# A decoder layer on one core: the softmax division on VectorE, steps of the static order moved, and cross-attention values by query tile in halves

### What does this kernel compute?

```python
def _L0_attn_ref(x, Wv, bv, Wo, bo):
    p = jnp.einsum('bsd,ed->bse', x, Wv) + bv
    p = p.reshape(b, s, h, dk).transpose(0, 2, 1, 3)
    q = k = v = p
    scores = jnp.einsum('bhqd,bhkd->bhqk', q, k) / math.sqrt(dk)
    attn = jax.nn.softmax(scores, axis=-1)
    out = jnp.einsum('bhqk,bhkd->bhqd', attn, v)
    out = out.reshape(b, s, h * dk)
    return jnp.einsum('bsd,ed->bse', out, Wo) + bo

def _L0_xattn_ref(memory, query, b, seq_len):
    k_mem, v_mem = jnp.split(memory, 2, axis=2)
    Q = _split_heads(query, NUM_HEADS) * dh ** (-0.5)
    Kh, Vh = _split_heads(k_mem, NUM_HEADS), _split_heads(v_mem, NUM_HEADS)
    logits = jnp.einsum('bhqd,bhkd->bhqk', Q, Kh) + b
    valid = (jnp.arange(S)[None, :] < seq_len[:, 0:1]).astype(jnp.float32)
    logits = logits + MASK_VALUE * (1.0 - valid)[:, None, None, :]
    weights = jax.nn.softmax(logits, axis=-1)
    out = jnp.einsum('bhqk,bhkd->bhqd', weights, Vh)
...
    x = x + _L0_attn_ref(_layernorm(x, axis=-1), L0_attn_Wv, L0_attn_bv, L0_attn_Wo, L0_attn_bo)
    x = x + _L0_xattn_ref(ctx_2048, _layernorm(x, axis=-1), L0_xattn_b, itok_Bx1_68_817)
    x = x + _L0_ffn_ref(_layernorm(x, axis=-1), L0_ffn_w_gate, L0_ffn_w_up, L0_ffn_w_down)
```

### What does the change do?

The multiplication by the reciprocal (`divide`) moves from GpSimd to VectorE. GpSimd's sums become four separate steps per group in slots 9, 12 and 17. In cross attention, groups 0 to 2, the second denominator and what follows it move one slot back. Statistics and scaling of the next sequence's first norm move from the slots between the attentions into the self attention; the projection and the feed-forward start one slot later. The value step is made in two halves of two heads each; in self-attention group 0 and cross groups 2 and 3 the first half is two slots earlier. Cross values use the self attention's form: 128 queries to a product, with the query tile (not the head) in the output's partitions; the denominators and the final addition follow that order.

```diff
-OUT_AT = 33
-PROJ_AT = 14
-FIRST_FFN = 19
+PROJ_AT = 15
+FIRST_FFN = 20
...
-    return OUT_AT + (k if g < 2 else k // 2)
+    return 33 + k if g < 2 else 32 + k // 2
...
-                    put(at + HG * kt + HG - 1 + LAG, AFTER, ("values", b, x, g, kt))
+                    early = 2 if (x, g) in ((SA, 0), (CA, 2), (CA, 3)) else 0
+                    put(at + HG * kt + HG - 1 + LAG - early, AFTER, ("values", b, x, g, kt, 0))
+                    put(at + HG * kt + HG - 1 + LAG, AFTER, ("values", b, x, g, kt, 1))
                 put(at + 18, AFTER, ("evacuate", b, x, g))
+                put(at + 9, AFTER, ("sums", b, x, g, 1, 0))
+                put(at + 12, AFTER, ("sums", b, x, g, 1, 2))
+                put(at + 17, AFTER, ("sums", b, x, g, 3, 0), ("sums", b, x, g, 3, 2))
+                late = 1 if x == CA and g < G - 1 else 0
                 put(at + 19, AFTER, ("denom", b, x, g, 0))
-                put(at + 22, AFTER, ("denom", b, x, g, 1))
-                put(at + 23, AFTER, ("den_copy", b, x, g))
+                put(at + 22 + late, AFTER, ("denom", b, x, g, 1))
+                put(at + 23 + late, AFTER, ("den_copy", b, x, g))
                 if x == SA:
                     for q in range(T):
-                        put(at + 26 + q // 2, OTHER, ("divide", b, g, q))
-                    put(at + 29, OTHER, ("fold", b, g))
+                        put(at + 25 + q, OTHER, ("divide", b, g, q))
+                    put(at + 30, OTHER, ("fold", b, g))
...
             for t in range(T):
-                put(mid_slot(b, 2 + 2 * t), OTHER, ("stats", 1, b + 1, t))
-            put(mid_slot(b, 9), OTHER, ("rstd", 1, b + 1, (0, 1, 2, 3)))
+                put(sa_slot(b, 44 + t), OTHER, ("stats", 1, b + 1, t))
+            put(sa_slot(b, 48), OTHER, ("rstd", 1, b + 1, (0, 1, 2, 3)))
             for t in range(T):
-                put(mid_slot(b, 11 + 3 * t), OTHER, ("scale", 1, b + 1, t))
+                put(sa_slot(b, 51 + 3 * t), OTHER, ("scale", 1, b + 1, t))
...
         at = ca_slot(b, UNITS * 3 + 29)
-        for half in (0, 1):
-            put(at + 2 * half, OTHER, ("stats", 3, b, 2 * half), ("stats", 3, b, 2 * half + 1),
-                ("rstd", 3, b, (2 * half, 2 * half + 1)))
+        for t, later in enumerate((0, 1, 10, 14)):
+            put(at + later, OTHER, ("stats", 3, b, t))
+        put(at + 1, OTHER, ("rstd", 3, b, (0, 1)))
+        put(at + 14, OTHER, ("rstd", 3, b, (2, 3)))
...
-                    pe.wait_ge(exp_done, UNITS * u + HG * (kt + 1))
-                    for j in range(HG):
-                        if x_ == CA:
-                            last = nc.tensor.matmul(attn[DH * j:DH * (j + 1), :], head_values(x_, kt, g, j),
-                                                    probs[:, kt, j, :], start=kt == 0, stop=kt == T - 1)
-                        else:
...
+                    pe.wait_ge(exp_done, UNITS * u + HG * kt + 2 * (half + 1))
+                    for j in (2 * half, 2 * half + 1):
...
+                        for i in range(T):
+                            last = nc.tensor.matmul(attn[DH * i:DH * (i + 1), P * j:P * (j + 1)],
+                                                    head_values(x_, kt, g, j),
+                                                    probs[:, kt, j, P * i:P * (i + 1)],
...
-                        summed = probs[:, slot, i, :] if x_ == CA else probs[:, slot, :, P * i:P * (i + 1)]
+                        summed = probs[:, slot, :, P * i:P * (i + 1)]
...
+                    if q == T - 1:
+                        u = use(b, SA, g)
+                        dve.wait_ge(inverted, T * (G * b + g + 1))
+                        dve.wait_ge(attn_out, u + 1)
+                        need(dve, div_used, u)
+                        nc.vector.tensor_tensor(attn_div[:], attn_raw[:, g % 2, :], den[:], ALU.mult).then_inc(div_done, 1)
...
-                elif kind == "values" and step[4] % 2:
-                    _, b, x_, g, kt = step
+                elif kind == "sums":
+                    _, b, x_, g, kt, j = step
                     pool.wait_ge(values_done, T * use(b, x_, g) + kt + 1)
-                    for j in (0, 2):
-                        nc.gpsimd.tensor_tensor(probs[:, kt, j:j + 2], probs[:, kt - 1, j:j + 2],
-                                                probs[:, kt, j:j + 2], ALU.add).then_inc(sums, 1)
-                elif kind == "divide" and step[3] == T - 1:
...
-                    nc.gpsimd.tensor_tensor(attn_div[:], attn_raw[:, g % 2, :], den[:], ALU.mult).then_inc(div_done, 1)
+                    nc.gpsimd.tensor_tensor(probs[:, kt, j:j + 2], probs[:, kt - 1, j:j + 2],
+                                            probs[:, kt, j:j + 2], ALU.add).then_inc(sums, 1)
...
-                    nc.gpsimd.tensor_tensor(res2[:, :, P * g:P * (g + 1)], res1[:, :, P * g:P * (g + 1)],
-                                            attn_div[:].rearrange("p (t e) -> p t e", t=T),
+                    nc.gpsimd.tensor_tensor(res2[:, :, P * g:P * (g + 1)].rearrange("p t (j d) -> p t j d", j=HG),
+                                            res1[:, :, P * g:P * (g + 1)].rearrange("p t (j d) -> p t j d", j=HG),
+                                            attn_div[:].rearrange("p (j t d) -> p t j d", j=HG, t=T),
                                             ALU.add).then_inc(div_used, 1)
```

More of the change, by code:

```diff
@@ L157, in layout @@
                 else:
-                    put(at + 25, OTHER, ("back_d", b, g))
-                    put(at + 26, OTHER, ("back_r", b, g), ("back_o", b, g))
-                    put(at + 27, OTHER, ("back_add", b, g))
+                    put(at + 25 + late, OTHER, ("back_d", b, g))
+                    put(at + 26 + late, OTHER, ("back_r", b, g), ("back_o", b, g))
+                    put(at + 27 + late, OTHER, ("back_add", b, g))
         if b > 0:
@@ L189, in layout @@
                 put(at + KD, OTHER, ("proj_add", b + 1, t))
-                put(at + KD + 1, OTHER, ("proj_t", b + 1, t))
-                put(at + KD + 2, UNIT, ("proj_lo", b + 1, t))
+                put(at + KD + 2, OTHER, ("proj_t", b + 1, t))
+                put(at + KD + 4, UNIT, ("proj_lo", b + 1, t))
             for g in range(G):
-                at = max(PROJ_AT + KD * T + 3, UNITS * (g + 1) + 1)
+                at = max(PROJ_AT + KD * T + 4, UNITS * (g + 1) + 1)
                 put(ca_slot(b, at), AFTER, ("stack_proj", b + 1, g))
         at = ca_slot(b, UNITS * 3 + 29)
-        for half in (0, 1):
-            put(at + 2 * half, OTHER, ("stats", 3, b, 2 * half), ("stats", 3, b, 2 * half + 1),
-                ("rstd", 3, b, (2 * half, 2 * half + 1)))
+        for t, later in enumerate((0, 1, 10, 14)):
+            put(at + later, OTHER, ("stats", 3, b, t))
+        put(at + 1, OTHER, ("rstd", 3, b, (0, 1)))
+        put(at + 14, OTHER, ("rstd", 3, b, (2, 3)))
         for t in (0, 1):
-            put(at + 2 + t, OTHER, ("scale", 3, b, t))
-            put(at + 4 + t, OTHER, ("norm", 3, b, t))
-            put(at + 5 + t, OTHER, ("norm_lo", 3, b, t))
+            put(at + 3 + t, OTHER, ("scale", 3, b, t))
+            put(at + 5 + t, OTHER, ("norm", 3, b, t))
+            put(at + 6 + t, OTHER, ("norm_lo", 3, b, t))
     for c in range(MH):
@@ L645, in do @@
                 elif kind == "values":
-                    _, b, x_, g, kt = step
+                    _, b, x_, g, kt, half = step
                     u = use(b, x_, g)
-                    if kt == 0:
+                    if kt == 0 and half == 0:
                         need(pe, attn_out, u)
@@ L651, in do @@
                             pe.wait_ge(v_in, 16 * (b + 1))
-                    pe.wait_ge(exp_done, UNITS * u + HG * (kt + 1))
-                    for j in range(HG):
-                        if x_ == CA:
-                            last = nc.tensor.matmul(attn[DH * j:DH * (j + 1), :], head_values(x_, kt, g, j),
-                                                    probs[:, kt, j, :], start=kt == 0, stop=kt == T - 1)
-                        else:
[L660 to L666, removed]
+                    pe.wait_ge(exp_done, UNITS * u + HG * kt + 2 * (half + 1))
[4 more added lines that the diff above has]
+                                                    probs[:, kt, j, P * i:P * (i + 1)],
+                                                    start=kt == 0 and j == 0, stop=kt == T - 1 and j == HG - 1,
+                                                    skip_group_check=True)
+                    if half == 1:
+                        last.then_inc(values_done, 1)
                 elif kind == "denom":
```

### What did one profiled run look like?

The page is one execution under the profiler, slowest core; times in us unless marked ns, Lnnn a source line. Parts: engine busy times, 40 slices in busy tenths (PEclk is TensorE's granted clock), DMA queues, the critical chain, the costliest instruction groups (busy, mean ns, idle before and its releaser), DMA issues.

```text
span 1970.3 us, 34665 instructions
## 1 busy us (share of the span) xinstructions
PE 1748.3 (89%) x13632; PEld 873.5 (44%) x13632; DVE 1237.5 (63%) x2155; ACT 906.1 (46%) x1807; POOL 948.8 (48%) x730
## 2 busy tenths in 40 slices
PE   3886989899898998999999998989989999899979
PEld 2231335453454435553355533555345542555246
DVE  3656667575667657585674757667575756747433
ACT  1462555335552455524653355524555245542632
POOL 1252366524664256633665246643467326662542
PEclk9686999999999999999999999999999999999989
DMA  4732061102401034110511124110341104211000
GB/s 132 155 119 87 9 135 28 45 27 41 114 24 45 20 53 111 35 32 11 114 55 41 27 38 116 29 45 20 49 106 29 42 17 76 66 35 28 12 1 22
DMA packets 109396, 107.86 MB, mean 55 GB/s; under 512 B 38297, under 2 KB 87833, under 8 KB 108209
## 3 DMA queue, kind: packets, MB, share of 16 engines
q1 hardware_dynamic: 107186, 105.37, 22.3%
q10 hardware_dynamic: 2048, 0.27, 0.1%
HBM read 46.58 MB, written 8.41 MB: 28 GB/s over the span
## 4 chain that ended last, share of the span: by engine, by line
PE 58%; DVE 21%; POOL 10%; ACT 4%; issue 4%; DMA 2%; SPq 1%; DVEq 0%; POOLq 0%; ACTq 0%
PE score_a L627 9%; PE work L738 9%; DVE negmax L952 8%; POOL probs L1046 8%; PE score_b L643 7%; PE work L721 6%; PE attn L655 6%; PE attn L661 5%; PE work L704 5%; PE work L676 5%; PE work L600 5%; DVE den L958 4%; DVE hraw L998 2%; DVE th L994 2%; PE work L588 1%
## 5 line engine op out<-in xcount | busy, mean ns | idle before, releaser
L952 DVE TENSOR_REDUCE negmax<-score_a 128x1 f32<-128x512 f32 x1024 | 682.3, 685 | 381.1 <-PE score_a L627 375.2
L1046 POOL TENSOR_TENSOR probs<-probs 128x1024 f32<-128x1024 f32 x256 | 598.2, 2357 | 548.1 <-PE attn L655 360.5
L803 ACT ACTIVATE probs<-score_b 128x512 f32<-128x512 f32 x1024 | 594.9, 598 | 511.7 <-PE score_b L643 504.3
L627 PE MATMUL score_a<-k_stack,q_stack 99*128 99x512 f16 (+1 forms) x1024 | 409.1, 401 | 97.8 <-DVE negmax L952 77.8
L643 PE MATMUL score_b<-q_stack,k_stack 100*128 100x512 f16 (+1 forms) x1024 | 397.0, 390 | 20.6 <-ACT probs L803 18.2
L627 PEld LDWEIGHTS score_a<-k_stack,q_stack 99*128 99x128 f16 (+1 forms) x1024 | 100.4, 98 | 328.1 <-DVE negmax L952 234.8
L1072 POOL TENSOR_TENSOR hid<-hraw,hid 128x256 f16<-128x256 f32 x192 | 134.6, 701 | 225.9 <-ACT hid L848 225.8
L738 PE MATMUL work<-wd,hid 128*128 128x512 f16 x768 | 188.7, 391 | 22.0 <-DVE hraw L998 22.0
L721 PE MATMUL work<-x3T,wg 128*128 128x256 f16 x1536 | 200.9, 274 | 5.6 <-DVE x3T L928 5.6
L721 PE MATMUL work<-x3T,wu 128*128 128x256 f16 x1536 | 200.3, 273 | 0.0
L721 PEld LDWEIGHTS work<-x3T,wg 128*128 128x128 f16 x1536 | 149.2, 98 | 56.7 <-issue 18.0
(11 more groups left out here) (75 smaller groups left out, 1417.4 us busy)
## 6 DMA issues: line engine op xcount, KB each, us to landing
k_stack<-pqT SPq DMA_DIRECT2D x192, 128.0 KB
q_stack<-pqT SPq DMA_DIRECT2D x96, 128.0 KB
xin<-in_x SPq DMA_DIRECT2D x32, 256.0 KB, 7.7
res<-in_x SPq DMA_DIRECT2D x8, 1024.0 KB, 5.4
v_ctx<-in_ctx SPq DMA_DIRECT2D x8, 1024.0 KB, 6.1
keyT<-in_ctx_kT SPq DMA_DIRECT2D x32, 256.0 KB, 3.4
out<-res SPq DMA_DIRECT2D x32, 256.0 KB, 2.0
q_stack<-actT SPq DMA_DIRECT2D x96, 64.0 KB
```

Of the source, the lines that this page charges most:

```text
L627: nc.tensor.matmul(score_a[:, n % 2, :], q_stack[0:K_MAX[x_], g, j, P * t:P * (t + 1)], k_stack[0:K_MAX[x_], g, j, :], start=True, stop=Tr ...
L803: nc.scalar.activation(probs[:, kt, j, :], score_b[:, n % 2, :], ACT.Exp, scale=(1.0 / (SP_ * SP_ * DH ** 0.5), 1.0 / CA_SCORE)[x_]).then_ ...
L952: nc.vector.tensor_reduce(negmax[:, g % 2, T * j + t:T * j + t + 1], score_a[:, n % 2, :], AX_X, ALU.max, negate=True).then_inc(max_done, 1)
L1046: nc.gpsimd.tensor_tensor(probs[:, kt, j:j + 2], probs[:, kt - 1, j:j + 2], probs[:, kt, j:j + 2], ALU.add).then_inc(sums, 1)
```

### How long did it take before?

| | |
|---|---|
| median of 3 runs | 1973.59 us |
| profiled execution | 1972.14 us, span 1970.3 us |
| TensorE (PE) busy | 1748.3 us (89%) |
| VectorE (DVE) busy | 1237.5 us (63%) |
| ScalarE (ACT) busy | 906.1 us (46%) |
| GpSimd (POOL) busy | 948.8 us (48%) |
| one sum of probabilities on GpSimd, L1046 | 2357 ns, 256 of them |
| one division on GpSimd, L1054 | 1291 ns |
| VectorE busy from 858 to 880 us, between the attentions | 21.42 of 22.00 us |
| PEclk in that stretch | 1.00 |

### What happened to the run time?

The kernel now needs 1.0% more time.

The changed kernel takes 1994.78 us (median of 4 runs, 1993.64 to 1995.72) against 1974.55 us for the kernel before in the same series. The ratio is 1.0105, with a 95% interval of 1.009 to 1.012: 20.2 us slower.

The account below looks back on a forecast made before the run. The bound was TensorE at its granted full clock, plus waits where the static order of steps stops it. Savings of 35 us less 15 us of added product time gave 20 us less, near 1954 us, range 1928 to 1980 us.

Parts of the forecast that it names:

- The stop ahead of the down product: TensorE's 22.0 us wait before the down product: spreading GpSimd's first two sums and moving the division to VectorE returns 15 us.
- VectorE pays with the division, but in self attention it has room: On VectorE, which takes the division from GpSimd: self attention was said to have room for it; no size given.
- The sums ahead of the denominators: TensorE's 17.0 us wait for GpSimd's sums: one more slot before the second denominator in three of four cross groups removes 10.
- The maxima: TensorE's 77.8 us wait for VectorE's maxima: moving next-sequence statistics and scaling from between the attentions returns some 10 us.
- TensorE's added product time: TensorE's value steps: 128 x 0.04 = 5 us for the new form, 96 x 0.10 = 10 us for cutting, 15 us.
- The other side: TensorE carries waits on, 15 us of product time stay, VectorE's divisions delay maxima: near 1985 us; chance of slower 0.18.

### Why was the prediction wrong?

**The main cause.** The forecast was 20 us faster, near 1954 us; the kernel became 20.2 us slower, because the next sequence's projection was moved one slot later and its transposes, low halves and loads one to two slots more (of these the diff above shows only the projection's own slot). With the old slots put back in the changed kernel it took 1969.8 us, 24.2 us less beside the kernel before; with the later slots alone in the kernel before it took 1992.5 us, 19.6 us more. The low halves, what the first float16 copy of the projection leaves over, come too late to be loaded before the next sequence's first maxima need them: in the sequence that was read, the loads were issued from 950.32 to 953.87 us, landed 4.47 us after that, and TensorE stood 3.75 us and then ran part of the next microseconds at the lower clock. The wait was 33.5 us over the run instead of 9.2 us, and it fell to 12.8 us with the old slots. Between the two profiled executions, with the late and with the old slots, lie 27.8 us of span (24.2 us by the medians). Of these 12.6 us are TensorE standing (221.0 against 208.4 us): the wait for the loads is 20.7 us longer with the late slots, other waits together 8.1 us shorter. The other 15.2 us are longer busy time (1772.9 against 1757.7 us) at a lower mean granted clock, 0.950 against 0.958. How much of it the clock makes was not separated, but the lower clock is not needed for most of the price: in the kernel before with the later slots alone, 19.6 us slower, it was 0.959 against 0.960.

Everything else in the change, taken together, came to -4.0 us beside the kernel before, with an interval that reaches no change; only the cut of the value steps was tried by itself among these other steps.

The step of the forecast that failed is a term left at nothing without a reason. It weighed the division, the moved statistics and scaling, the sums and TensorE's added products, and said nothing of the later projection, which alone cost 19.6 to 24.2 us. The code had the warning: the loads wait for the last low half, and the first maxima of the next sequence wait for the loads. The trace of before showed no such wait after the start, which meant only that the slack had not been used up.

**The stop ahead of the down product** was to give back 15 of 22.0 us, since the low half of the feed-forward's hidden values, which GpSimd makes, would no longer stand behind GpSimd's sums and division. The stop went to 0.5 us, but 17.3 + 11.5 = 28.8 us of stops for the same producer appeared ahead of the output projection and of a transpose. The forecast's words that failed here are "VectorE pays with the division, but in self attention it has room". VectorE's timeline of the changed kernel at the end of a self attention, GpSimd's under it:

```profile
832.38 2.22 DVE L927 TENSOR_SCALAR xin<-xin,mv,rs 128x512 f32<-128x512 f32 x1
834.52 0.94 DVE L965 RECIPROCAL den<-den 128x128 f32<-128x128 f32 x1
...
835.93 1.74 DVE L965 RECIPROCAL den<-den 128x128 f32<-128x128 f32 x2
837.71 0.69 DVE L971 TENSOR_TENSOR attn_div<-attn_raw,den 128x512 f32<-128x512 f32 x1
838.32 0.54 DVE L927 TENSOR_SCALAR xin<-xin,mv,rs 128x512 f32<-128x512 f32 x1
838.77 0.41 DVE L1007 SCALAR_TENSOR_TENSOR th<-th,work 128x256 f32<-128x256 f32 x1
839.22 0.42 DVE L1011 SCALAR_TENSOR_TENSOR hraw<-th,work 128x256 f32<-128x256 f32 x1
```

```profile
831.97 2.35 POOL L1058 TENSOR_TENSOR probs<-probs 128x1024 f32<-128x1024 f32 x1 [3.42 <-PE attn L667]
```

The moved scaling, the reciprocals and the moved division stand in one row ahead of the feed-forward's step, which frees the bank that TensorE wants. In this stretch TensorE is busy 21.02 of 25 us, and VectorE 18.50:

```profile
815.00:840.00 25.00, 21.02 (x245) 13.06 (x244) 18.50 (x34) 13.87 (x30) 16.12 (x14) 1.00 0.11 28
```

The like stretch before, 808 to 833 us, had 21.04 and 11.66 us. The queue behind GpSimd became a queue behind VectorE. This is read from the trace: no run put the division or the scaling back by itself.

**The sums ahead of the denominators** were to give 10 of 17.0 us, and this wait was 13.9 us in the changed kernel. But it was 17.1 us with the projection back in its old slots, and 13.9 us too in the kernel before with the later slots alone. So the later projection made the 3.1 us, and no gain shows for the extra slot ahead of the second denominator. **The maxima** were to give 10 of 77.8 us and gave 21.6: VectorE was relieved more than forecast. Between the attentions of the sequence that was read, these waits fell from 3.85 us in five to 1.40 us in two. With both the later projection and the cut of the value steps into halves undone the kernel took 1964.4 us, 9.4 us less than before. But its later sequences took 232.0 us each, as before, and the gain lies in the first, which reached its cross values 8.0 us earlier. In a steady sequence what the change takes off the waits and what it adds come out even.

**TensorE's added product time** was sized at 15 us, 5 for the form by query tile and 10 for cutting 96 steps in two. The value products grew by 22.2 us (289.0 to 311.2 us), nearly all of it the cut (20.2 us, or 0.21 us for each cut where 0.10 was forecast): a half takes 0.57 to 0.61 us until the next product and starts 0.09 us later behind a score product. The form by query tile alone costs next to nothing, 1.01 us a step instead of 1.00. In time the cut was worth 2.7 us with the projection late and 5.4 us with it back, so most of that product time did not reach the end. With the old slots, whole steps in place of halves made TensorE 12.3 us less busy (1757.7 to 1745.4 us), not 20.2, as neighbouring records overlap, and it stood 8.5 us longer (208.4 to 216.9 us): most of what the cut costs in products it gives back in waits.

**The other side** was told as 1985 us, by waits carried on, product time that stays and late maxima. The first happened in part: TensorE stood 222.0 us before and 221.0 us after, and with the projection back in its old slots 208.4 us, so 13.6 us of waits went, not the 35 forecast. TensorE was then 9.4 us busier (1748.3 to 1757.7 us). The waits for the maxima became shorter, not longer, and the main cause was not among the three.

### What carries over to other kernels?

In a kernel with a fixed order, price every step that moves, also by one slot, by its slack: from the last writer through the issue and landing of the loads to the first reader; no wait in the trace says only that slack is not yet zero. Count a removed wait as a gain only when the engine that takes over the work has a gap at that very place, not over the phase. Where the first instance of a loop gains and the later ones do not, look at one steady period by itself.

### What did the runs show of the hardware?

- A scaling on VectorE that took 0.54 us by itself took 2.22 us while GpSimd ran a sum of 2.35 us; it ended at 834.60 us, just behind the sum's end at 834.32 us. The division moved to VectorE took 0.69 us in the 15 of 32 cases that no GpSimd instruction overlapped, 1.26 to 2.04 us in the other 17, and 1.24 us in the mean, against 1.29 us on GpSimd. The Trainium skill, "SBUF — State Buffer", section "Who interferes with whom", says that "only the shared port pair causes contention, and it's an exclusive lock"; the trace agrees, by 2.22 against 0.54 us and by the division's two groups. Work taken from GpSimd to VectorE can so remain behind GpSimd.
- In the kernel before with its value steps cut into halves of two heads, two cross products took as long as four, 0.98 against 1.00 us. The Trainium skill, "TensorE: Matmul & The Clock Gate", section "Why this matters for your kernels", has small products run side by side when each goes to its own 32 partitions of the output; the trace agrees, with four in the time of two. With the query tile in those partitions a half fills all four places and took 0.57 us in the cross attention.
- Loads between two buffers on the chip landed 4.47 us after the end of the last issue, with the six issues of one group behind one another for 3.55 us (950.32 to 953.87 us). The Trainium skill, "DMA: Bandwidth & Descriptors", section "Rules for kernel authors", advises to issue a load early and wait late; here the lead fell 3.75 us short in the sequence that was read. With three of the six issued from ScalarE instead, its exponentials were held for 2.98 us.
- Soon after TensorE had stood 3.75 us, score products took up to 0.63 us instead of 0.38, and the granted clock from 954 to 964 us was 0.83. With ScalarE issuing three of the loads, TensorE stood 2.21 us for exponentials, and the four products of the denominators behind it took 1.94 us instead of 1.07. These two waits cost more than their length. Others did not: in the kernel before with the later slots alone, the granted clock stayed at 1.00 around all seven waits of 1.60 to 2.04 us, and in the kernel before it was 1.00 from 832 to 842 us, behind a wait of 3.07 us.
